# A mixture-of-experts attention kernel: two low-part steps set elsewhere in the order of VectorE and GpSimd

### What does this kernel compute?

```python
D, H, P, E, K = 256, 16, 64, 8, 2
q = _rope(einsum('bsd,hdp->bhsp', x, Wq)); k = _rope(einsum('bsd,hdp->bhsp', x, Wk))
gv = _gate(x, Wsel_v)                        # sigmoid scores, the top 2 of 8 experts kept
v = einsum('bsd,bhse,hedp->bhsp', x, gv, Wv)
att = softmax(einsum('bhsp,bhtp->bhst', q, k) / sqrt(P))
o = einsum('bhst,bhtp->bhsp', att, v)
go = _gate(x, Wsel_o)
out = einsum('bhsp,bhse,hepd->bsd', o, go, Wo)
```

### What does the change do?

On VectorE the rope's shuffle gets a function of its own, and the low parts of the second head's first two blocks are set ahead of the shuffle and ahead of the addition. The third maximum of the ranking moves, within a pair ahead of the addition, at a pair's end behind the last low part; there the low part of query and key comes ahead of the fourth maximum. On GpSimd, at a pair's end, the value-weight low parts are made ahead of the third and fourth ranking steps. No operation is added or dropped.

```diff
@@ gpsimd, batch
                 if coming:
                     rank_two(it + 1, ahead)
-                    rank_three(it + 1)
-                    rank_four(it + 1, ahead)
                 if more_pairs:
                     low_half(j + 1, "wv", 0)
                     low_half(j + 1, "wv", 1)
+                if coming:
+                    rank_three(it + 1)
+                    rank_four(it + 1, ahead)
@@ vector, turn_raw
                 dve.tensor_tensor(rot[:, 0:2, :], ps[:, RAW:RAW + 2, :], cos[:, :, :], ALU.mult).then_inc(rot_done, 1)
+
+            def swap_halves(it):
+
                 turned = rot[:, 2:4, :].rearrange("p a s -> p (a s)")
                 dve.stream_shuffle(turned, turned, HALVES).then_inc(rot_done, 1)
@@ vector, batch
                 gate_outputs(it, 3)
                 if more or more_pairs:
                     turn_raw(it + 1)
+                low_outputs(it, 0)
+                if more or more_pairs:
+                    swap_halves(it + 1)
+                low_outputs(it, 1)
+                if more:
+                    tops(*coming, 2)
+                if more or more_pairs:
                     rotate(it + 1)
-                low_outputs(it, 0)
-                low_outputs(it, 1)
-                if more or more_pairs:
-                    tops(*coming, 2)
                 low_outputs(it, 2)
                 low_outputs(it, 3)
-                if more or more_pairs:
+                if more_pairs:
+                    tops(*coming, 2)
+                    low_qk(it + 1)
+                    tops(*coming, 3)
+                elif more:
                     tops(*coming, 3)
                     low_qk(it + 1)
```

More of the change, by code:

```diff
@@ L1401, in start @@
                 turn_raw(0)
+                swap_halves(0)
                 rotate(0)
```

### Where does the old version spend its time?

How to read it: one execution, slowest core, us unless ns; L and a number is a source line. 1 busy time by engine, 2 the same in 40 slices (tenths; PEclk the granted TensorE clock), 3 DMA queues, 4 the chain that set the end, 5 groups by cost and what they waited for, 6 DMA issues and landing times. The chain is left out here.

```text
span 4522.4 us, 54798 instructions
## 1 busy us (share of the span) xinstructions
PE 3882.3 (86%) x16256; PEld 2704.3 (60%) x16256; DVE 3556.1 (79%) x3884; ACT 2045.4 (45%) x3761; POOL 2873.1 (64%) x2524
## 2 busy tenths in 40 slices
PE   6777776777764899999999999999999999999887
PEld 2233333333322677777777777777777777777676
DVE  5999999999995677677777677677677677677598
ACT  4544544545532344444444444444444444444443
POOL 2757757758663666666666766766666666666444
PEclk8887777877876999999999999999999999999898
DMA  1000000000002100000000000000100100000001
GB/s 37 0 10 14 24 9 14 24 10 14 19 10 95 45 14 14 35 14 14 35 10 18 35 9 19 35 9 9 39 14 9 39 14 9 19 14 12 31 28 42
DMA packets 48727, 97.83 MB, mean 22 GB/s; under 512 B 3571, under 2 KB 33139, under 8 KB 46229
## 3 DMA queue, kind: packets, MB, share of 16 engines
q1 hardware_dynamic: 47620, 92.94, 5.9%
q0 software_dynamic: 1040, 4.19, 0.2%
HBM read 80.34 MB, written 16.78 MB: 21 GB/s over the span
## 5 line engine op out<-in xcount | busy, mean ns | idle before, releaser
L702 DVE TENSOR_TENSOR_SCAN state<-dA,dBx 128x2048 f32<-128x2048 f32 x128 | 726.5, 5676 | 26.3 <-POOL y_part L289 21.3
L1230 ACT ACTIVATE prob<-ps_b,negmax 128x512 f32<-128x512 f32 x512 | 346.7, 688 | 849.6 <-DVE negmax L1345 849.6
L286 POOL TENSOR_TENSOR state<-state,c_copy 128x1024 f32<-128x1024 f32 x120 | 345.8, 2881 | 374.7 <-DVE state L702 374.7
L1339 DVE TENSOR_TENSOR vg<-ps_b,gates 128x1024 f32<-128x1024 f32 x256 | 313.6, 1225 | 307.0 <-PE ps_b L1072 307.0
L961 POOL TENSOR_TENSOR qk_full<-vg 128x512 f32<-128x512 f32 x256 | 329.9, 1289 | 329.4 <-DVE vg L1339 329.4
L1070 PE MATMUL ps_b<-ogT_high,wo_high 128*128 128x512 f32 x1024 | 413.6, 404 | 77.2 <-DVE ogT_low L1384 76.9
L549 ACT ACTIVATE dA<-dt,a_neg 128x511 f32<-128x511 f32 x512 | 327.8, 714 | 320.9 <-DVE state L702 320.6
L1070 PE MATMUL ps_b<-wv_high,xT_high 128*128 128x512 f32 x1024 | 419.9, 410 | 35.6 <-POOL wv_low L954 35.6
L372 PE MATMUL ps_a<-xp_high,ident_r 33*128 33x512 f32 x256 | 162.0, 633 | 331.5 <-DVE dBx L692 306.4
L289 POOL TENSOR_TENSOR y_part<-y_part,state 128x1024 f32<-128x1024 f32 x120 | 403.5, 3362 | 9.4
L1071 PE MATMUL ps_b<-wv_low,xT_high 128*128 128x512 f32 x1024 | 405.0, 395 | 0.0
(11 more groups left out here) (236 smaller groups left out, 9798.0 us busy)
## 6 DMA issues: line engine op xcount, KB each, us to landing
xT<-xT_scratch SPq DMA_DIRECT2D x65, 512.0 KB, 3.3
wv<-in_wv SPq DMA_DIRECT2D x8, 1024.0 KB, 4.9
wo<-in_wo SPq DMA_DIRECT2D x8, 1024.0 KB, 7.0
x_in<-in_x SPq DMA_DIRECT2D x8, 512.0 KB, 4.6
x_a<-in_x SPq DMA_DIRECT2D x8, 512.0 KB, 5.3
x_scratch<-x_a SPq DMA_DIRECT2D x8, 512.0 KB, 2.9
xT_scratch<-x2T SPq DMA_DIRECT2D x8, 512.0 KB, 2.6
scores_scratch<-sg SPq DMA_DIRECT2D x8, 512.0 KB, 3.5
```

Source lines behind the costliest of these rows:

```text
L286: pool.tensor_tensor(state, state, c, ALU.mult).then_inc(hc_part_done, 1)
L702: dve.tensor_tensor_scan(h[n % 2][:, :, :].rearrange("p c s -> p (c s)"), dA[n % 2][:, :, :].rearrange("p c s -> p (c s)"), dBx[n % 2][:, ...
L1230: act.activation(prob[h][:, t, :], ps[:, score_bank(t) + h, :], ACT.Exp, bias=negmax[:, t, h:h + 1], accum_out=total[:, h, t:t + 1]).then_ ...
```

### What were the times without the change?

| | |
|---|---|
| time, median of three runs | 4522.21 us (4515.9 to 4522.73) |
| the profiled execution's own time | 4524.23 us |
| its span | 4522.4 us |
| mean granted clock of TensorE | 0.911 |
| TensorE busy | 3882.3 us, 86% |
| VectorE busy | 3556.1 us, 79% |
| GpSimd busy | 2873.1 us, 64% |
| ScalarE busy | 2045.4 us, 45% |

### Did it help?

New time over old: 0.9729, so faster.

| | before | after |
|---|---|---|
| time, median (runs) | 4521.15 us (4) | 4397.27 us (4393.01 to 4402.51, 4) |
| ratio | | 0.9729, 95% interval 0.9712 to 0.9745 |
| span of the profiled execution | 4522.4 us | 4391.6 us |
| TensorE busy | 86% | 88% |
| VectorE, GpSimd busy | 79%, 64% | 81%, 67% |

The change makes the kernel faster by 124 us, 2.7%. The forecast was 4385 us with a range of 4368 to 4415, so the time lies in the range and 12 us above the likeliest value.

The account below looks back on a forecast made before the run. TensorE was taken to bound the stage. From 4522 us, 94 us (63 iterations) and 46 us (seven pair ends) came off, giving 4382; 4385 us was taken, since the third low part has no slack, range 4368 to 4415.

Parts of the forecast that it names:

- About 1.49 us an iteration.: Second head's first low part, set ahead of VectorE's shuffle and add: 1.23 us idle plus about 0.26 us, 94 us over 63.
- The three low parts come just in time, the third with no slack.: Second head on VectorE: low parts ready near 2424.9, 2426.8 and 2428.8, wanted by TensorE at 2426.1, 2427.5 and 2428.9.
- Query-key low parts and gates have slack: VectorE and GpSimd, each iteration: about 1 us or more in hand, so a new TensorE wait was doubted.
- the fear that later ranking results would cost a new wait in every iteration: Strongest way to no gain: VectorE and GpSimd collide, TensorE waits 2.3 us per iteration for scores or gates; 4530 us; doubted.
- Gates come about 0.9 us later, near 1829.0, when VectorE first wants them: Pair's end: gates slip about 0.9 us behind GpSimd's moved value-weight work, to near 1829.0, just when VectorE first wants them.
- The value-weight low parts end before TensorE asks for them.: GpSimd at a pair's end: both halves end near 1824.5 instead of 1832.7, TensorE asks near 1826.0; 5.1 us wait removed.
- A pair's end nets 6.5 us beside the iteration's own gain.: Removed wait of 5.1 us and slow matmuls, some 2 us, less 0.7 us late work: 6.5 us, seven times, 46 us.
- the late work behind the move: Pair's end: output-weight low parts and the value sums behind them run late against TensorE, priced at 0.7 us.

### Why the prediction came out right in direction and main mechanism, and 12 us too low

The main cause of the gain is the order in which VectorE serves TensorE. TensorE bounds the attention stage, and in each iteration it sat idle for 1.2 us for the low part of the second head's first block, which stood on VectorE behind the rope's shuffle and addition. With that low part ahead of them the iteration falls from 42.26 to 40.78 us. With this order alone the kernel took 4439.9 us against 4521.8: 82 of the 124 us. Most of the rest comes at the pair ends from GpSimd's new order, which takes away a wait of 5.1 us for the value-weight low parts. The forecast had both.

- "About 1.49 us an iteration." Measured 1.47. The idle time in the profile was 1.23 us; the rest, the slow start behind a wait and the modelled tail ahead of it, is real time as well. Over the 48 ordinary iterations that can be compared this is 71 us.
- "The three low parts come just in time, the third with no slack." Right in ordinary iterations: TensorE has no wait for them left. Wrong at pair ends, where the third one was late by 0.48 us idle, seven times.
- "Query-key low parts and gates have slack", against the fear that later ranking results would cost a new wait in every iteration. Right in ordinary iterations: no new wait appeared, although the third ranking step's first operation took 1.22 us instead of 0.41 there, beside VectorE's addition.
- "Gates come about 0.9 us later, near 1829.0, when VectorE first wants them" (at a pair's end). Wrong in size: counted from VectorE's sine product they came 2.8 us later, and VectorE sat idle for 1.6 us for them. GpSimd's two value-weight subtractions took 5.74 us instead of 4.65 and its first operation behind them 1.38 instead of 0.41, 2.1 us that the forecast, with the lengths apart, had left out.
- "The value-weight low parts end before TensorE asks for them." Right: they ended at 1808.6, TensorE asked at 1809.9. The wait of 5.1 us is gone at all seven pair ends. With it went the stretch at half clock behind it: in the kernel before, the granted clock was 1.00 over the 7 us up to the first of these waits, 0.51 over the 4 us behind it, that is 1.2 GHz, and 1.00 again in the 5 us after that. In the Trainium skill, the page "TensorE: Matmul & The Clock Gate", section "What's actually happening", has it that the array's clock is throttled by default and that activity releases it. The trace agrees: half clock behind the idle time, full clock once TensorE had worked again.
- "A pair's end nets 6.5 us beside the iteration's own gain." This is the step that failed, by size. The two iterations around a pair's end fell by 7.5 us, where the forecast came to 9.5 (6.5 and twice 1.49); seven times 2.0 us is 14 us. The terms of the forecast summed to 4382 us, and 3 us were added for the third low part's lack of slack; that it was late by 0.48 us seven times, 3.4 us in all, fits these 3 us, though it happened at the pair ends alone. So 14 us too little less those 3 is about the miss of 12. The term that was mis-sized is the late work behind the move: priced at 0.7 us, it costs 2.3.

Why 2.3 us: the price took GpSimd's and VectorE's operations at the lengths that they had apart, and the move puts them on top of each other. The rope's addition (two SBUF operands) took 2.23 us instead of 1.22 beside GpSimd's subtraction, the query-key low part 2.02 instead of 1.22, and the subtractions 5.74 instead of 4.65. With the value-weight work at the pair ends cut to a sixteenth, the kernel took 4383.8 us and a pair's end cost 0.5 us instead of 2.3. With the output-weight work at the pair starts cut to an eighth it took 4385.9 us and the cost was 0.9 us: the third low part was as late as before, but TensorE no longer waited for the exponentials and the value sums. So about 1.4 us of the 2.3 are the exponentials and value low parts, late behind a GpSimd that has 9.4 us of weight work (lengths apart) in a row with its ranking, and 0.9 us stay with the third low part, which the held addition makes late; the value-weight work has a share in both. The 0.5 us that its removal left may lie in VectorE's own order at a pair's end, where the third maximum stands behind the last low part: GpSimd then sat idle for 3.4 us for it. No run moved it, so this is not shown. The late work makes 1.6 us of the miss of 2.0 at a pair's end. Some 0.3 us more is the slow stretch behind the old wait, which was longer at the first pair's end, the one that was read, than at the later ones (91.7 us there against 91.4 on average), and the rest is rounding.

The same holding makes the two halves of the change need one another, which the prediction did not see: it summed them. GpSimd's new order alone gained only 21 us (4501.1 us), since with the rope's addition still ahead of the first low part, TensorE waited 3.24 us for it at a pair's end and then ran at a granted clock of 0.50, for over 5 us at the first one. VectorE's new order alone left TensorE waiting 6.1 us for the value-weight low parts at each pair's end. Alone the two gain 82 and 21 us, together 124. (In the run with VectorE's order alone the pair ends had the order of ordinary iterations, not quite that of the change, so the difference of 21 us is not exact.) The forecast of the whole was little hurt, for the new order on VectorE takes the first two low parts out from behind the held addition.

### What carries over to other kernels?

Where one engine is the bound and waits for a short operation, look at what stands ahead of it on the serving engine: an order change alone was worth 1.47 us of each 42.26 us iteration. When work on GpSimd is moved, look at which VectorE operations it comes to lie beside: in these runs those with two SBUF operands took up to 3.24 us instead of 1.22, and what was behind them in order was late with them. Two reorderings at the same spot should be priced together, not summed from rows taken apart.

### What did the runs show of the hardware?

- The lengths fit a wait until the other engine's operation ends, and not two operations that slow each other. With GpSimd's order alone VectorE's addition started 0.2 us after GpSimd's first subtraction (2.3 us long apart) and took 3.24 us; with the whole change it started 1.25 us after it and took 2.23. In both it ended near 3.5 us behind the start of the subtraction, which is the 2.3 us of the one and the 1.22 us of the other in a row. The subtraction behind it is longer in turn: the fourteen value-weight subtractions took 2331 to 2362 ns before the change and 2402 to 3387 ns after. In the Trainium skill, the page "SBUF — State Buffer", section "Who interferes with whom", calls the contention on the port pair that VectorE and GpSimd share an exclusive lock, and has a VectorE instruction with two SBUF inputs contend with a GpSimd instruction that reads SBUF. These lengths agree with it, and so does the output low part, with one of its operands in PSUM, that kept 0.70 us.
- With an idle time of 3.24 us, where GpSimd's order alone was changed, the granted clock of TensorE was 1.00 in the 5 us up to it and 0.50 in the 5.6 us behind it. The idle times of 1.23 us in each iteration of the kernel before left it at 1.00 (2420 to 2426 and 2427.5 to 2431.5 us).
